# A causal attention layer with ternary FFN on 8 cores: the last head group's probabilities turned by VectorE and DMA, packed inputs, and the last LayerNorm applied behind the FFN product

## What was changed

- Last group: granules 0 to 5 are turned by flip and waves, with exponentials written in the blocked layout; only granules 6 and 7 (t jobs 6 to 9) stay with TensorE. Half 1 thus mixes both ways. VectorE also takes some of the lop splits of groups 1 to 3 from GpSimd, and all of group 3's.
- Inputs: one packed vector in DRAM holds every block in the layout and order in which it is loaded; the positions travel with bias, gamma and beta. x's first two loads swap places. v of group 0 is issued once the last x has landed, o of group 0 later still.
- Last LayerNorm: TensorE transposes the plain rows; the FFN product of them is multiplied by the inverse deviation on the way out, and the mean's part, (-mean x inverse deviation) times the column sums of gamma x weight, is added with the residual and the bias. The column sums come from four more matmuls of the job "bw", which moves from behind the last o job to among the last group's t jobs.
- New orders of all five lists; fewer warming matmuls at the start (46 + 4 + 1 for 57 + 23 + 6).

```diff
 TENSOR = (
-    ("warm", 57), ("x", 4), ("warm", 23, 1), ("x", 1), ("q", 0, 0), ("q", 1, 0), ("warm", 6, 2), ("qk", 0, 0),
...
-    ("s", 5, 3), ("t", 1, 3), ("s", 3, 3), ("u", 1, 1, 2), ("u", 1, 0, 2), ("t", 4, 3), ("s", 6, 3), ("t", 0, 3),
-    ("t", 5, 3), ("z", 0, 2), ("t", 9, 3), ("t", 3, 3), ("t", 2, 3), ("z", 1, 2), ("t", 8, 3), ("t", 7, 3),
-    ("t", 6, 3), ("u", 0, 0, 3), ("u", 0, 1, 3), ("u", 1, 0, 3), ("u", 1, 1, 3), ("o", 1, 2), ("z", 0, 3),
-    ("z", 1, 3), ("o", 0, 2), ("o", 1, 3), ("o", 0, 3), ("bw",), ("xf", 1), ("xf", 0), ("ff", 1), ("ff", 0),
...
+    ("warm", 46), ("x", 4), ("x", 1), ("q", 0, 0), ("warm", 4, 1), ("q", 1, 0), ("x", 0), ("qk", 0, 0), ("qk", 1, 0),
+    ("qk", 3, 0), ("qk", 2, 0), ("warm", 1, 2), ("x", 2), ("x", 3), ("s", 2, 0), ("s", 5, 0), ("s", 7, 0),
+    ("s", 4, 0), ("q", 1, 1), ("s", 0, 0), ("s", 6, 0), ("t", 1, 0), ("q", 0, 1), ("s", 3, 0), ("s", 1, 0),
...
+    ("u", 1, 0, 1), ("qk", 0, 3), ("qk", 2, 3), ("o", 0), ("z", 0, 1), ("qk", 3, 3), ("z", 1, 1), ("qk", 1, 3),
+    ("u", 0, 0, 2), ("s", 5, 3), ("s", 3, 3), ("o", 1), ("s", 4, 3), ("u", 1, 1, 2), ("u", 1, 0, 2), ("s", 0, 3),
+    ("s", 1, 3), ("u", 0, 1, 2), ("s", 2, 3), ("s", 6, 3), ("s", 7, 3), ("t", 6, 3), ("z", 0, 2), ("t", 7, 3),
+    ("z", 1, 2), ("t", 8, 3), ("bw",), ("t", 9, 3), ("u", 1, 0, 3), ("u", 1, 1, 3), ("u", 0, 1, 3), ("u", 0, 0, 3),
+    ("o", 1, 2), ("z", 0, 3), ("z", 1, 3), ("o", 0, 2), ("o", 1, 3), ("o", 0, 3), ("xf", 1), ("xf", 0), ("ff", 1),
+    ("ff", 0),
 )
 SCALAR = (
...
-    ("stat", 6), ("o", 0, 3), ("rstd", 6), ("stat", 5), ("rows", 6), ("rstd", 5), ("rows", 5), ("bw",), ("xf", 1),
-    ("xf", 0), ("ff", 1), ("ff", 0),
...
+    ("lop", 1, 0, 3), ("z", 0, 2), ("t", 7, 3), ("z", 1, 2), ("t", 8, 3), ("lop", 1, 1, 3), ("bw",), ("t", 9, 3),
+    ("zlo", 0, 2), ("u", 1, 0, 3), ("inv", 3), ("lop", 0, 1, 3), ("lop", 0, 0, 3), ("u", 1, 1, 3), ("u", 0, 1, 3),
+    ("u", 0, 0, 3), ("o", 1, 2), ("z", 0, 3), ("z", 1, 3), ("zlo", 1, 3), ("o", 0, 2), ("o", 1, 3), ("stat", 6),
+    ("o", 0, 3), ("rstd", 6), ("stat", 5), ("xf", 1), ("pre", 1), ("xf", 0), ("rstd", 5), ("ff", 1), ("pre", 0),
+    ("ff", 0),
 )
 GPSIMD = (
...
 SYNC = (
-    ("x", 4), ("x", 1), ("load", "q", 0), ("x", 0), ("x", 2), ("load", "k", 0), ("x", 3), ("pos",), ("load", "v", 0),
-    ("load", "o", 0), ("load", "q", 1), ("load", "k", 1), ("load", "q", 2), ("load", "k", 2), ("small",),
-    ("wave", 1, 3, 0), ("wave", 1, 1, 0), ("wave", 1, 2, 0), ("wave", 1, 0, 0), ("load", "q", 3), ("invout", 0),
-    ("load", "v", 1), ("load", "k", 3), ("invin", 0), ("wave", 0, 1, 1), ("wave", 0, 2, 1), ("wave", 0, 3, 1),
-    ("wave", 0, 0, 1), ("load", "o", 1), ("invout", 1), ("wave", 1, 0, 1), ("wave", 1, 1, 1), ("wave", 1, 3, 1),
-    ("wave", 1, 2, 1), ("invin", 1), ("load", "v", 2), ("wave", 0, 1, 2), ("wave", 0, 2, 2), ("wave", 0, 0, 2),
-    ("wave", 0, 3, 2), ("wave", 1, 0, 2), ("wave", 1, 2, 2), ("wave", 1, 3, 2), ("wave", 1, 1, 2), ("invout", 2),
-    ("load", "o", 2), ("invin", 2), ("load", "v", 3), ("load", "o", 3), ("invout", 3), ("invin", 3), ("out", 1),
-    ("out", 0),
+    ("x", 1), ("x", 4), ("load", "q", 0), ("x", 0), ("x", 2), ("load", "k", 0), ("x", 3), ("small",), ("after", 3),
+    ("load", "v", 0), ("load", "q", 1), ("load", "k", 1), ("load", "q", 2), ("wave", 1, 3, 0), ("wave", 1, 1, 0),
+    ("load", "k", 2), ("load", "o", 0), ("wave", 1, 0, 0), ("load", "q", 3), ("wave", 1, 2, 0), ("wf",),
+    ("load", "v", 1), ("load", "k", 3), ("invout", 0), ("wave", 0, 3, 1), ("wave", 0, 0, 1), ("load", "o", 1),
+    ("wave", 0, 2, 1), ("wave", 0, 1, 1), ("invin", 0), ("wave", 1, 0, 1), ("invout", 1), ("wave", 1, 3, 1),
+    ("wave", 1, 1, 1), ("wave", 1, 2, 1), ("wave", 0, 1, 2), ("invin", 1), ("load", "v", 2), ("wave", 0, 0, 2),
+    ("wave", 0, 2, 2), ("wave", 0, 3, 2), ("wave", 1, 3, 2), ("wave", 1, 2, 2), ("invout", 2), ("wave", 1, 1, 2),
+    ("wave", 1, 0, 2), ("load", "o", 2), ("invin", 2), ("load", "o", 3), ("wave", 1, 1, 3), ("wave", 1, 0, 3),
+    ("wave", 1, 3, 3), ("wave", 1, 2, 3), ("wave", 0, 2, 3), ("wave", 0, 0, 3), ("wave", 0, 1, 3), ("wave", 0, 3, 3),
+    ("load", "v", 3), ("invout", 3), ("invin", 3), ("out", 1), ("out", 0),
...
+    pairs, own = [("x", p) for p in range(S // P // 2)], ("x", S // P // 2)
+    widths = {own: TOK // P * D, **{p: 2 * D for p in pairs}}
+    for G in range(GROUPS):
+        for which in "qkvo":
+            widths[which, G] = D // P * HD
+    widths["wf"] = D // P * D
+    widths["small"] = D + 2 * (D // P) + P + 1
+    first = [own, ("x", 1), ("q", 0), ("x", 0), ("x", 2), ("k", 0), ("x", 3), "small"]
+    order = first + [b for b in widths if b not in first]
+    at, where = 0, {}
+    for b in order:
+        where[b] = (at, widths[b])
+        at += P * widths[b]
+    return where, at
...
+    def by_waves(half, G):
+
+        n = sum((g, G) not in by_tensor for g in range(half * HALF, (half + 1) * HALF))
+        assert all((half * HALF + k, G) not in by_tensor for k in range(n))
+        return n
...
+        def turned_half(half, G):
+
+            n = by_waves(half, G)
+            blocks = half * HALF + n
+            flat = turn[half].rearrange("p b j g i -> p (b j g i)")[:, 0:A * blocks * n * Q]
+            return flat.rearrange("p (b j g i) -> p b j g i", b=A, j=blocks, i=Q)
+
+        def turned_probs(g, G):
+
+            return turned_half(g // HALF, G)[:, :, 0:g + 1, g % HALF, :]
+
+        def chunk(half, part, c, G):
+            n, wide = HEADS // chunks(half, G), by_waves(half, G)
+            return pT[half][:, part, c * n:(c + 1) * n, 0:half * HALF + wide, 0:wide * Q]
+
+        def issue_wave(engine, half, a, G):
+
+            n = by_waves(half, G)
+            engine.wait_ge(flip_ready, max(flip_no[g, G] for g in range(half * HALF, half * HALF + n)))
+            if G > 0:
+                engine.wait_ge(job_done, max(job["u", half, kd, G - 1] for kd in range(KD)) + 1)
+            if waves(half, G) == 1 and n == HALF:
+                engine.wait_ge(turn_clear, clear_no["clear", half])
+            for b in range(A):
+                engine.dma_start(f32(pT[half][b * Q:(b + 1) * Q, LO, a, 0:half * HALF + n, 0:n * Q]),
+                                 turned_half(half, G)[a * Q:(a + 1) * Q, b, :, :, :].rearrange("p j g i -> p j (g i)")
+                                 ).then_inc(wave_in[half][a], 16)
 
         def score_tile(g, G):
             return scores[:, tile_no[g, G] % 2, score_columns(g)]
...
-                wait_rows(pe, p)
-                rows = [rows_of(t) for t in ln_tiles(p)] if p < OWN else [
-                    own_norm[:, t % OT, :] for t in ln_tiles(p)]
+                if p > OWN:
+                    pe.wait_ge(job_taken, job["o", p - OWN - 1, LAST] + 1)
+                else:
+                    wait_rows(pe, p)
+                rows = [own_norm[:, t % OT, :] if p == OWN else rows_of(t) for t in ln_tiles(p)]
...
-                    for i, (kd, a) in enumerate([(kd, a) for kd in range(KD) for a in (LO, HI)]):
-                        mm = pe.matmul(dst[:, 0:D], beta_r[:, a, kd:kd + 1].broadcast_to([P, P]), wf_s[:, kd, :],
-                                       start=(i == 0), stop=(i == 3))
+                    for n, vector in enumerate((beta_r, gamma_r)):
+                        for i, (kd, a) in enumerate([(kd, a) for kd in range(KD) for a in (LO, HI)]):
+                            mm = pe.matmul(dst[:, n * D:(n + 1) * D], vector[:, a, kd:kd + 1].broadcast_to([P, P]),
+                                           wf_s[:, kd, :], start=(n == 0 and i == 0), stop=(i == 3), skip_group_check=True)
...
                 dve.wait_ge(probs_ready, tile_no[g, G] + 1)
-                dve.transpose(turned_probs(g), turned_probs(g)).then_inc(flip_ready, 1)
+                dve.transpose(turned_probs(g, G), turned_probs(g, G)).then_inc(flip_ready, 1)
+
+            def low_probs(half, c, G):
+
+                dve.wait_ge(phi_ready, hip_no[half, c, G])
+                dve.tensor_tensor(chunk(half, LO, c, G), f32(chunk(half, LO, c, G)), f32(chunk(half, HI, c, G)),
+                                  ALU.subtract).then_inc(plo_by_vector, 1)
...
-                    dve.tensor_tensor(bias_s, src[:, 0:D], bias_s, ALU.add).then_inc(job_taken, 1)
+                    dve.tensor_tensor(bias_s, src[:, 0:D], bias_s, ALU.add)
+                    dve.tensor_copy(gamma_sums, src[:, D:2 * D]).then_inc(job_taken, 1)
                 else:
                     t = item[1]
-                    dve.wait_ge(resid_ready, 1 + [i for i in GPSIMD if i[0] == "bias"].index(("bias", t)))
-                    dve.tensor_tensor(acc[:, t, :], src[:, 0:D], acc[:, t, :], ALU.add).then_inc(job_taken, 1)
+                    dve.wait_ge(pre_ready, pre_no["pre", t])
+                    dve.scalar_tensor_tensor(out=acc[:, t, :], in0=src[:, 0:D], scalar=rstd[:, SECOND + t:SECOND + t + 1],
```

(80 more changed lines are left out.)

166 lines of the change are left out of this document (77 added, 89 removed), and 21 rows, old and new, of tables (SCALAR, TENSOR, VECTOR).

## The program it belongs to

```python
def _layernorm(x, axis=-1, eps=1e-05):
    m = jnp.mean(x, axis=axis, keepdims=True)
    v = jnp.var(x, axis=axis, keepdims=True)
    return (x - m) / jnp.sqrt(v + eps)
...
# x [2, 1024, 256]; W_Q, W_K, W_V [16, 128, 256]; W_O [16, 256, 128]; weight [256, 256]; float32
    q = jnp.einsum('bsd,hed->bhse', x, W_Q)
    k = jnp.einsum('bsd,hed->bhse', x, W_K)
    v = jnp.einsum('bsd,hed->bhse', x, W_V)
    scores = jnp.einsum('bhse,bhme->bhsm', q, k) * scale
    scores = jnp.where(causal, jnp.float32(-1000000000.0), scores)
    pattern = jax.nn.softmax(scores, axis=-1)
    z = jnp.einsum('bhsm,bhme->bhse', pattern, v)
    out = jnp.einsum('bhse,hde->bsd', z, W_O)
...
    xn = layernorm(x, ln_gamma, ln_beta)      # mean, variance + 1e-5, times gamma, plus beta
    w_q = ternary_quantize(weight)            # clip(round(w / (mean|w| + 1e-5)), -1, 1)
    return jnp.einsum('bsi,oi->bso', xn, w_q) + bias
...
    x = x + _L0_attn_ref(_layernorm(x, axis=-1), L0_attn_W_Q, L0_attn_W_K, L0_attn_W_V, L0_attn_W_O)
    x = x + _L0_ffn_ref(_layernorm(x, axis=-1), L0_ffn_weight, L0_ffn_bias, L0_ffn_ln_gamma, L0_ffn_ln_beta)
```

## Where the time went without the edit

| | |
|---|---|
| time, median of 3 runs | 181.6 us (181.16 to 181.65) |
| span of the profiled execution, slowest core | 178.7 us (cores 177.6 to 178.7) |
| TensorE matmul busy | 170.3 us (95%), 1130 instructions |
| VectorE, ScalarE, GpSimd busy | 106.5 (60%), 100.0 (56%), 107.9 us (60%) |
| chain that ended last | TensorE 67%, GpSimd 16%, DMA 6%, VectorE 5% |
| DMA | 21.13 MB, 9071 packets, 3808 of them under 2 KB |

### Its profile

How to read it: one execution, slowest core, us unless ns; L and a number is a source line. 1 busy time by engine, 2 the same in 40 slices (tenths; PEclk the granted TensorE clock), 3 DMA queues, 4 the chain that set the end, 5 groups by cost and what they waited for, 6 DMA issues and landing times.

```text
span 178.7 us, 3109 instructions; the slowest of 8 cores (177.6 to 178.7 us)
## 1 busy us (share of the span) xinstructions
PE 170.3 (95%) x1130; PEld 156.4 (87%) x1130; DVE 106.5 (60%) x224; ACT 100.0 (56%) x186; POOL 107.9 (60%) x76
## 2 busy tenths in 40 slices
PE   5988999999998999999999999999999999999963
PEld 5987789999997989998988999999988899889952
DVE  1488867888572566779777514843441297812583
ACT  3479774788772347678734416859452389311230
POOL 5278979999999208259999006987980501700211
PEclk9999999999999999999999999999999999999995
DMA  5797206469889442597230345995233003000001
GB/s 124 242 282 263 107 0 204 122 136 205 218 267 171 111 112 83 130 205 171 86 117 0 73 107 117 205 207 161 80 116 119 0 4 102 16 0 0 4 0 59
DMA packets 9071, 21.13 MB, mean 118 GB/s; under 512 B 2016, under 2 KB 3808, under 8 KB 9056
## 3 DMA queue, kind: packets, MB, share of 16 engines
q1 hardware_dynamic: 9056, 20.93, 43.1%
HBM read 12.26 MB, written 0.28 MB: 70 GB/s over the span
## 4 chain that ended last, share of the span: by engine, by line
PE 67%; POOL 16%; DMA 6%; DVE 5%; SPq 2%; issue 1%; ACT 1%
PE ring L609 43%; PE scores L609 20%; DMA keys_raw<-in_keys 6%; POOL pT L501 5%; POOL wk_s L508 3%; PE ring L684 2%; POOL xn L521 1%; POOL wv_s L496 1%; POOL wo_s L496 1%; DVE qk L994 1%; POOL wq_s L508 1%; POOL wv_s L493 1%; POOL wo_s L493 1%; PE ring L778 1%; SPq L430 1%
## 5 line engine op out<-in xcount | busy, mean ns | idle before, releaser
L609 PE MATMUL scores<-xT,qk 128*128 128x512 f32 (+3 forms) x288 | 55.0, 344 | 0.1
L609 PE MATMUL ring<-pT,xn 128*128 128x512 f32 (+3 forms) x288 | 54.4, 344 | 0.6 <-POOL pT L501 0.6
L609 PEld LDWEIGHTS ring<-pT,xn 128*128 128x128 f32 x288 | 47.7, 188 | 7.1 <-POOL pT L501 0.7
L501 POOL TENSOR_TENSOR pT<-pT 128x1024 fp32r<-128x1024 f32 x16 | 38.7, 2437 | 22.7 <-ACT pT L855 22.7
L609 PEld LDWEIGHTS scores<-xT,qk 128*128 128x128 f32 x288 | 46.3, 189 | 5.3 <-DVE qk L994 0.4
L847 ACT ACTIVATE turn<-scores,negmax 128x384 f32<-128x384 f32 (+7 forms) x32 | 23.6, 741 | 17.8 <-DVE negmax L935 17.3
L935 DVE CUSTOM_DVE_ANT_0 scores<-scores,mask 128x384 f32<-128x384 f32 (+7 forms) x32 | 24.3, 764 | 12.8 <-PE scores L609 12.6
L994 DVE TENSOR_TENSOR uT<-ring,uT 128x512 fp32r<-128x512 f32 x16 | 10.9, 687 | 29.8 <-ACT uT L912 29.8
L912 ACT ACTIVATE uT<-ring 128x512 fp32r<-128x512 f32 x16 | 9.6, 598 | 26.2 <-PE ring L609 26.2
L948 DVE STREAM_TRANSPOSE turn<-turn 128x768 f32<-128x768 f32 (+7 forms) x20 | 16.3, 825 | 6.0 <-ACT turn L847 5.9
L855 ACT ACTIVATE pT<-pT 128x1024 fp32r<-128x1024 f32 x16 | 16.8, 1056 | 0.0
(11 more groups left out here) (100 smaller groups left out, 210.9 us busy)
## 6 DMA issues: line engine op xcount, KB each, us to landing
pT<-turn SPq DMA_DIRECT2D x48, 128.0 KB, 2.4
wq_raw<-in_wq SPq DMA_DIRECT2D x4, 512.0 KB, 5.5
wk_raw<-in_wk SPq DMA_DIRECT2D x4, 512.0 KB, 5.2
wv_raw<-in_wv SPq DMA_DIRECT2D x4, 512.0 KB, 4.2
wo_raw<-in_wo SPq DMA_DIRECT2D x4, 512.0 KB, 4.7
keys_raw<-inv_rows SPq DMA_DIRECT2D x4, 512.0 KB, 5.8
pT<-turn SPq DMA_DIRECT2D x32, 64.0 KB, 2.0
keys_raw<-in_keys SPq DMA_DIRECT2D x4, 256.0 KB, 8.0
```

The source lines that it names most:

```text
L501: pool.tensor_tensor(chunk(half, LO, c), f32(chunk(half, LO, c)), f32(chunk(half, HI, c)), ALU.subtract).then_inc(plo_ready, 1)
L609: mm = pe.matmul(dst, stationary(a), moving(m), start=(first and i == 0), stop=(last and i == len(kinds) - 1), skip_group_check=True)
```

## Expected

The prediction took TensorE to bound the kernel, busy almost without a gap from 19.92 to about 171 us. Its terms, -2.6 + 1.25 + 0.6 - 0.5 - 1.5 = -2.75 us, gave 178.8 us, range 176.6 to 181.2.

## On the chip

Run time went up by 6.7%.

The changed kernel takes 193.6 us (median of 4 runs, 191.38 to 193.95), the kernel before 181.38 us beside it: a ratio of 1.067, 95% interval 1.061 to 1.074. It is 12.2 us slower, where a time 2.8 us shorter was forecast. The profiled execution took 193.83 us, with spans of the cores between 183.8 and 191.7 us. In some executions of any of these kernels the cores of a die, or two of them, show a lower granted clock than the others and the time is some per cent longer; such executions are left out of the times and ratios, unless a number is given with the clocks of its cores.

The account below looks back on a forecast made before the run.

Parts of the forecast that it names:

- new waits: Flips, waves and splits replace evictions on the other engines; most expected hidden, with 0.6 us put on new waits.
- strongest case for the other side: Last group's waves come late for the weighted rows, TensorE waits 4 us, head gains nothing: 183.5 us; slower given 0.09.
- The other engines' busy share of 60%: Other engines are about 60% busy, so most of the flips, waves and splits replacing evictions should be hidden.
- The last group loses 21 transposes, 2.6 us.: Last group on TensorE: 21 of 36 transposes leave, at 1.47/12 us each, shortening the time by 2.6 us.
- The product behind the FFN weight costs 1.25 us in the full stretch.: Four matmuls added, first product moved from the tail to where TensorE is busy almost without a gap: 1.25 us lost.
- The tail wins 0.5 us, since VectorE keeps nearly all its work.: Last attention sum to last addition: mean and deviation leave the transposes' path; 5.25 us becomes about 4.7, 0.5 us won.
- The head wins 1.5 us as x lands earlier.: Before first scores: v and o behind x and larger reads land x, q, k earlier; 1.5 of 19.92 us won.

## Review

### Why the prediction was wrong

The measured 193.6 us lies 12.4 us above the forecast range's upper end of 181.2 us, and on the other side of the kernel before (181.4 us; ratio 1.067, interval 1.061 to 1.074).

**Main cause: loads queued between the waves of group 0.** The new list of the DMA queue puts three loads of 512 KB (k of group 2, o of group 0, q of group 3) between the four waves of group 0's half 1. These waves then landed 5.1 us after their issue in the median and up to 8.4 us, where they had taken 2.5 and at most 4.4 us before. ScalarE works its list in order and stood 5.35 us at the split of such a wave, and behind that split stood the exponential that TensorE needed. TensorE waited 5.3 us, and its next matmuls ran at 1.2 GHz for about 3.5 us. All eight cores show it: from the two where the slowest of these transfers landed after 6.0 and 6.1 us and TensorE waited 2.7 us, to the one where it took 8.9 us and TensorE waited 6.2 us. With only these loads moved out from between the waves, and the warming matmuls of before in both kernels, the time fell from 193.7 to 186.3 us on one chip, from a ratio of 1.040 (1.033 to 1.047) to the kernel before to one of 1.000 (0.997 to 1.004). By an estimate from the trace with the loads still in place, its wait of 4.8 us and half of the 3.4 us of matmuls at 1.2 GHz behind it make 6.5 of these 7.4 us. The ratio of 1.000 flatters the mended kernel, as on that chip two cores of the kernel before had a clock of 0.93 and its own had not; on the six other cores its spans were 182.6 us, against 181.0 us. The edit moved the loads out of the queue ahead of the waves and out of the same microseconds at once, so which of the two made the waves late is not shown: between 50 and 53 us the DMA engines of the changed kernel had no idle time (a share of 0.95 to 1.20).

The Trainium skill, page "DMA: Bandwidth & Descriptors", section "Queues, rings and completion order", says that on each DMA engine the descriptors of an issuing engine's queue are consumed in ring order. This fits the traces: the waves behind the loads landed late (8.4 us), and with the loads out of the way they landed after 2.3 us in the median and 3.8 us at most. The page "TensorE: Matmul & The Clock Gate" of the Trainium skill, in its Part 1 on the clock gate, has the idle state at 1.2 GHz and the busy one at 2.4 GHz; the changed kernel's granted clock of 0.50 behind both idle stretches agrees.

Point by point, as the prediction put it:

- *It had no term for the new orders of the lists, and priced new waits at 0.6 us, in the last group alone.* This is the step that failed. In the last group the price was about right: TensorE stood 0.8 us there for the low part of the last wave. But the large waits came in groups 0 to 2, the largest by the order of the DMA queue, where the prediction had no term at all, and TensorE's idle time rose by 11.3 us in the whole kernel, 7.8 us of it between 40 and 140 us, instead of by 0.6 us. Its strongest case for the other side (waves late in the last group, 183.5 us) had the mechanism, a wave that comes late, but the wrong group, and not the price of the clock (and its terms, a wait of 4 us for 0.6 us and nothing won in the head, add up to 183.75 us). The other engines' busy share of 60% was the argument for "hidden", and it says nothing on this: ScalarE was 51% busy in the changed kernel, and still stood 20.2 us for waves, since each of its splits stands at a fixed place of the list.
- *The last group loses 21 transposes, 2.6 us.* Right as a count: 46 transposes at 6.3 us became 25 at 3.7 us. That the kernel gains 2.6 us by it is not shown: in the best of the mended kernels, with the warming back and a clock of 0.99, TensorE was busy for 170.0 us in all, against 170.3 us before, as the column sums took 0.6 us and the score products and weighted rows 1.5 us more than before (55.8 and 55.1 us for 55.0 and 54.4 us), for which the traces show no reason. Whether the waves can be had for free in another order was not shown either. In the changed kernel TensorE had no gap from 140 to 170 us, and the wait of 0.8 us behind it. With the old orders and the last group alone changed, in an order of my own, the kernel took 1.080 (1.075 to 1.085) of the time before; 3.6 us of TensorE's waits there were for these waves, and 5.7 us for an exponential that my order had put too early.
- *The product behind the FFN weight costs 1.25 us in the full stretch.* Right in size: its eight matmuls have 0.7 and 0.6 us in the trace.
- *The tail wins 0.5 us, since VectorE keeps nearly all its work.* Right: from the last attention sum to the last addition's end it took 4.85 us, against 5.25 us before and 4.7 us forecast.
- *The head wins 1.5 us as x lands earlier.* Half of the mechanism was right. The last keys had landed by 11.8 us, 2.9 us earlier than the 14.7 us of before. But on the slowest core VectorE came to their statistics only at 16.5 us, and the first scores started at 21.8 us instead of 19.9 us. The own rows, now loaded second, reached VectorE 1.1 us later, and with 35 fewer warming matmuls TensorE stood idle around 7 and 9 us and did the first products at 1.2 GHz. The two cores that kept a clock of 1.00 through the first 20 us started the first scores at 18.6 and 19.3 us, the two at 0.83 at 21.6 and 21.8 us. With the warming back, the clock was 1.00 on all cores and the first scores started at 18.9 to 20.0 us (median 19.6), against 19.3 to 20.1 us (19.8) in the kernel before. So the loss was the missing warming, and of the 1.5 us forecast 0.2 us was left in the median, 0.7 us in the run with the group 0 loads moved as well. With all old orders and the packed inputs they started at 18.5 to 19.5 us (18.8), so packing by itself moved them by about 1 us. The whole kernel did not become faster by either: 193.7 us with the warming back, and 186.9 us against 186.3 us for the kernel before with packing and the new LayerNorm alone.

**What the rest is made of.** With the warming back and the loads of groups 0 to 2 moved out from between the waves, the kernel took 183.0 and 183.1 us, against 180.5 us for the kernel before on that chip. So about 2.6 us of the 12.2 us remain. TensorE's idle time is 2.5 us above that of the kernel before in that profile (10.9 against 8.4 us), in waits of up to 1.1 us for exponentials (1.5 us in sum) and up to 0.7 us for low-part splits on VectorE (1.4 us), the longest of these at the end of 10 us in which VectorE has no gap. That these come from the tightness of the new orders is argued from the trace and not tested.

### What to carry to other kernels

A load that nobody waits for still belongs to the critical path if it is queued ahead of a small transfer that somebody does wait for: when an order of DMA issues changes, look for each wait on a transfer, and count the bytes queued just before it. When a change brings new orders, price them as a change of their own, by the slack that the old trace shows between each arrival and its first reader, and not by the busy shares of the engines. A gap on TensorE costs more than its length once the clock falls with it: add the slow stretch. And look at all cores before explaining one: where two kernels are compared by their slowest cores, these can be different cores with different clocks.
